# The output projection of a token tile: one block of matmuls behind key tile 6, or three parts behind key tiles 5, 6 and 7

**Profiler page.** The page is one execution under the profiler, slowest core; times in us unless marked ns, Lnnn a source line. Parts: engine busy times, 40 slices in busy tenths (PEclk is TensorE's granted clock), DMA queues, the critical chain, the costliest instruction groups (busy, mean ns, idle before and its releaser), DMA issues.

```text
span 2931.9 us, 57373 instructions
## 1 busy us (share of the span) xinstructions
PE 2833.7 (97%) x15872; PEld 1639.2 (56%) x15872; DVE 2132.2 (73%) x3444; ACT 1766.3 (60%) x3142; POOL 1088.0 (37%) x1534
## 2 busy tenths in 40 slices
PE   7999999999999999999999999999999999999966
PEld 5444455555555555555555555555555555555555
DVE  5565567777777777777777777777777777677767
ACT  3666666666666666666666666666666666666631
POOL 1222233343343343343343343343343343344334
PEclk9999999999999999999999999999999999999987
DMA  5223242332332332332332332332332332222211
GB/s 153 84 78 84 77 110 72 98 96 71 98 96 71 96 97 71 96 97 71 96 98 71 96 90 78 95 98 71 86 106 71 94 98 77 74 77 81 65 56 41
DMA packets 273512, 251.76 MB, mean 86 GB/s; under 512 B 35248, under 2 KB 223792, under 8 KB 273200
## 3 DMA queue, kind: packets, MB, share of 16 engines
q1 hardware_dynamic: 197680, 209.14, 25.5%
q10 hardware_dynamic: 75776, 41.95, 4.8%
HBM read 108.41 MB, written 75.50 MB: 63 GB/s over the span
## 4 chain that ended last, share of the span: by engine, by line
PE 49%; DVE 27%; issue 16%; ACT 3%; POOL 1%; ACTq 1%; DVEq 1%; DMA 1%; SPq 0%; POOLq 0%
PE side L925 18%; PE context L976 17%; PE score L966 13%; DVE neg_max L741 10%; DVE mix L775 4%; ACT e_ring L576 3%; DVE stats L704 3%; DVE mix L780 2%; DVE gate L796 1%; DVE c_hi L695 1%; DVE x L765 1%; POOL v_scaled L441 1%; DVE att L757 1%; PE context L925 1%; DVE att L710 1%
## 5 line engine op out<-in xcount | busy, mean ns | idle before, releaser
L576 ACT ACTIVATE e_ring<-score,neg_max 128x1024 f32<-128x1024 f32 x1024 | 1133.8, 1112 | 769.8 <-DVE neg_max L741 766.7
L741 DVE TENSOR_REDUCE neg_max<-score 128x1 f32<-128x1024 f32 x1024 | 1203.8, 1217 | 267.3 <-PE score L966 267.3
L976 PE MATMUL context<-e_ring,v_scaled 128*64 128x512 f32 x4096 | 992.1, 605 | 24.4 <-POOL v_scaled L441 21.8
L441 POOL TENSOR_TENSOR v_scaled<-v_pair,e_inv 128x128 f32<-128x128 f32 x512 | 207.9, 406 | 1178.2 <-DVE e_inv L746 1145.3
L976 PEld LDWEIGHTS context<-e_ring,v_scaled 128*64 128x64 f32 x4096 | 248.5, 136 | 510.1 <-issue 428.3
L966 PE MATMUL score<-q_hi,k_hi 64*128 64x512 f32 x1024 | 457.6, 447 | 5.6 <-ACT e_ring L576 3.3
L966 PE MATMUL score<-q_hi,kx_hi 64*128 64x512 f32 x1024 | 457.8, 447 | 1.9
L966 PE MATMUL score<-q_lo,k_hi 64*128 64x512 f32 x1024 | 400.4, 391 | 0.0
L966 PE MATMUL score<-q_lo,kx_hi 64*128 64x512 f32 x1024 | 400.3, 391 | 0.0
L966 PE MATMUL score<-q_hi,k_lo 64*128 64x512 f32 x1024 | 399.5, 390 | 0.0
L966 PE MATMUL score<-q_hi,kx_lo 64*128 64x512 f32 x1024 | 399.4, 390 | 0.0
(11 more groups left out here) (158 smaller groups left out, 4864.9 us busy)
## 6 DMA issues: line engine op xcount, KB each, us to landing
kx_hi<-k_hi SPq DMA_DIRECT2D x256, 128.0 KB, 2.3
kx_lo<-k_lo SPq DMA_DIRECT2D x256, 128.0 KB, 2.4
v_pair<-v_scr SPq DMA_DIRECT2D x64, 512.0 KB, 4.0
c_scr<-c_out ACTq DMA_DIRECT2D x64, 512.0 KB, 3.2
c_in<-c_scr SPq DMA_DIRECT2D x64, 512.0 KB, 3.6
v_scr<-v_out SPq DMA_DIRECT2D x60, 512.0 KB, 3.2
w_raw<-in_wqk SPq DMA_DIRECT2D x128, 128.0 KB, 2.6
x_n<-in_x SPq DMA_DIRECT2D x64, 128.0 KB, 2.7
```

The lines of the kernel that those rows point to most:

```text
L441: pool.tensor_tensor(v_scaled[:, kt % 2, :].rearrange("p (h c) -> p h c", h=2), v_pair[:, s.par, kt, :].rearrange("p (h c) -> p h c", h=2) ...
L576: act.activation(e_ring[:, (2 * kt + h) % 4, :], score[h][:, :], ACT.Exp, bias=neg_max[:, kt % 2, h:h + 1], accum_out=e_sum[:, kt % 2, h:h ...
L741: dve.reduce_max(neg_max[:, kt % 2, h:h + 1], score[h][:, :], AX.X, negate=True).then_inc(max_done, 1)
L976: mm = pe.matmul(context[head_rows(h), halves(c)], v_scaled[:, kt % 2, head_rows(h)], e_ring[:, (2 * kt + h) % 4, halves(c)], start=kt == ...
```

**Starting point.**

| what | value |
|---|---|
| median of 3 runs | 2931.98 us |
| profiled execution, its time | 2933.67 us |
| profiled execution, its span | 2931.9 us |
| TensorE matmul (PE) busy | 2833.7 us (97%) |
| VectorE (DVE) busy | 2132.2 us (73%) |
| ScalarE (ACT) busy | 1766.3 us (60%) |
| GpSimd (POOL) busy | 1088.0 us (37%) |
| chain that ended last, by engine | PE 49%, DVE 27%, issue 16%, ACT 3% |
| mean granted TensorE clock | 0.987 |

**Computes.**

```python
x = L0_attn_x                                   # (8, 1024, 256)
# attention: x + layernorm(attn(layernorm(x)))
q = einsum('bsd,hpd->bhsp', x, q_w) + q_b       # 16 heads of 64; k and v alike
scores = einsum('bhqp,bhkp->bhqk', q, k) / sqrt(64)
attn = softmax(scores, axis=2)                  # over the queries
ctx = einsum('bhqk,bhkp->bqhp', attn, v)
out = ctx.reshape(B, S, 1024) @ l_w.T + l_b     # the output projection
# feed-forward: x + layernorm(ffn(layernorm(x)))
r = sigmoid(xr @ W_r); k = xk @ W_k             # xr, xk mix x with the token before
out = r * (square(relu(k)) @ W_v)
```

**Patch.**

`project_out` can now do all 8 groups in one call, as one accumulation of 24 matmuls. In the slot it is called once, behind key tile 6, in place of three calls with 2, 3 and 3 groups behind key tiles 5, 6 and 7. The waits ahead of it and the `att_done` behind it go with it. The calls in `last_slot` stay as they are.

```diff
             def project_out(n, part, odd=0):
                 c_hi, c_lo = context_parts(odd)
-                if part == 0:
+                if part in (0, None):
                     take(SIDE0, (post_step, post_at(n, "bias")))
                     pe.wait_ge(c_lo_done, n + 2)
+                groups = range(PAIRS) if part is None else range(*OUT_PARTS[part])
                 mm = split_product(side[0][:, 0:D],
                                    [(c_hi[:, g, :], c_lo[:, g, :], wl_hi[:, g, :], wl_lo[:, g, :])
-                                    for g in range(*OUT_PARTS[part])], first=part == 0, last=part == 2)
-                if part == 2:
+                                    for g in groups], first=part in (0, None), last=part in (2, None))
+                if part in (2, None):
                     mm.then_inc(att_done, 1)
@@ slot
-                    if kt >= 5 and s.post:
-                        project_out(n, kt - 5)
+                    if kt == 6 and s.post:
+                        project_out(n, None)
```

**Estimate beforehand.** It took a chain of waits alternating in each slot, VectorE at key tiles 0 to 2, then mostly TensorE, as the bound. 1.2 us over 56 slots, 67 us, on 2932 gave 2999 us, range 2965 to 3025.

**Outcome.** New time over old: 1.0189, so slower.

The changed kernel takes 2986.69 us (median of 4 runs, 2986.10 to 2987.87) against 2931.24 us of the kernel before, measured beside it: a ratio of 1.0189 with a 95% interval of 1.0171 to 1.0206, 55 us slower. The forecast was 2999 us with a range of 2965 to 3025.

A forecast was written before the change was run, and what follows sets the result against it.

The forecast's parts named there:

- Where the last part was free: Behind key tile 7, the projection's last part fills 1505.12 to 1506.40 while VectorE waits for the exponentials anyway, costing little.
- What an early `att_done` is worth: At the slot's end, `att_done` and the softmax arrive nearly together; raising `att_done` earlier alone gains at most some 0.1 us.
- The first part's move from key tile 5: The part of key tile 5 moves behind key tile 6; neutral where TensorE runs without waits.
- The cost of the moved matmuls, 1.28 us: The last part's 9 matmuls go ahead of the next slot's first scores, making everything after 1.1 to 1.3 us later.
- The second kind of slot, 1.6 us: In the next slot, key tile 6's block grows by 15 matmuls, about 2 us, less slack: 1.6 us later.
- slack of 0.4 us: At key tile 6 of the next slot, a loop of exponentials left TensorE some 0.4 us of slack.
- The number of slots: The loss was taken as 1.2 us in each of 56 slots, 67 us.
- TensorE's spare time at key tiles 0 to 2: TensorE has time over at key tiles 0 to 2, but it can't be used.

**Why the prediction was right, and which sizes in it were off.**

**The main cause.** The kernel walks in slots, one for each sequence and pair of heads. In a slot TensorE does 24 matmuls of the output projection as side work; behind the last of them it raises `att_done`, and VectorE's bias step in the next slot takes the result up. The last 9 of the 24 projection matmuls now stand ahead of the next slot's first scores on TensorE instead of behind them. VectorE's maxima of those scores had been starting without a wait; now they wait 1.00 us in a slot, and the slot grows from 44.00 to 45.06 us. With these 9 matmuls alone moved ahead the kernel took 2985.2 us; with them alone put back behind those scores, and `att_done` with them, but the other 15 still in one block, 2932.3 us; with 3 of them moved, 2948.2 us; the changed kernel takes 2986.7 us and the kernel before 2931.2 us.

**Where the last part was free.** A slot walks over key tiles 0 to 7. The prediction held that behind key tile 7 the last part of the projection fills a time in which VectorE waits for the exponentials anyway. Right: before the change the part ended at 1506.40 us and the inversion of the sums, which waits for the exponentials, began at 1506.28. The Trainium skill, page "TensorE: Matmul & The Clock Gate", section "Step-by-step: what each phase is for", says that matmuls keep their program order and only weight loads are pulled ahead; the trace agrees, since the scores start right behind the last of the 24 (first score matmul at 1529.55, last projection matmul at 1529.34).

**What an early `att_done` is worth.** The prediction said at most 0.1 us a slot. With the last 9 matmuls between the next slot's first scores and the last weighted product, the projection ended some 2 us ahead of its use and the kernel took 2932.8 us, against 2932.3 with the 9 behind that product: nothing.

**The first part's move from key tile 5.** The prediction called the move of the first 6 matmuls from behind key tile 5 to behind key tile 6 neutral where TensorE runs without waits. Right: with these 6 alone put back the kernel still took 2985.2 us.

**The cost of the moved matmuls, 1.28 us.** The prediction let the next slot's first scores come later by the whole 1.28 us that these 9 matmuls took where they stood, and took 1.2 us. Too large; they cost 1.08 us. The 1.28 us was the whole piece as the chain of waits shows it, and about 0.2 us of that belongs to having a piece of its own: within it matmuls follow each other every 0.12 us, but 0.22 us pass behind its first and 0.20 us between its last and the next scores. TensorE before the change:

```profile
1505.05 0.39 PE L925 MATMUL side<-wl_hi,c_hi 128*128 128x256 f32 x1
1505.27 0.28 PE L925 MATMUL side<-wl_lo,c_hi 128*128 128x256 f32 x1
1505.39 0.28 PE L925 MATMUL side<-wl_hi,c_lo 128*128 128x256 f32 x1
...
1506.11 0.28 PE L925 MATMUL side<-wl_hi,c_lo 128*128 128x256 f32 x1
1506.31 0.50 PE L966 MATMUL score<-q_hi,k_hi 64*128 64x512 f32 x1
```

Added to a piece that is there already, 9 matmuls cost 9 x 0.12 us; pieces of 15 and 24 take 1.98 and 3.06 us. Splitting the same work ahead of the scores into 15 and 9 brought the time up to 2993.5 us. The Trainium skill, page "TensorE: Matmul & The Clock Gate", section "Back-to-back issue gap", gives 262 cycles as the spacing of a matmul of 256 columns taken by itself, an estimate of 0.109 us at 2.4 GHz, which is the clock level here (granted clock 1.00 in this stretch); the trace is near it with 0.12.

**The second kind of slot, 1.6 us.** The prediction held that in every other slot the chain of waits comes over the exponentials and leaves TensorE some slack at key tile 6, and that there the scores come 1.6 us later: 15 more matmuls behind key tile 6, about 2 us, less 0.4 us of slack. This step was wrong. It left out that the block begins earlier, because the 6 matmuls of the first part are gone from key tile 5: in such a slot, read from the bias step that opens it (1506.51 before, 1534.42 after), the block starts at 37.17 us in place of 37.89, takes 1.80 us more, and so the scores come 1.08 us later (40.23 in place of 39.15). Nor was there slack of 0.4 us: 9 matmuls, 1.08 us, lengthened a slot by 1.06 us, and 3 matmuls, 0.36 us, by 0.32. Before the change the first head's scores are complete at 1502.56 and the maxima start at 1502.61; after it, where the maxima do wait for them, 1530.51 and 1530.55. So the maxima had been held by VectorE's preceding step and by the scores almost alike, and this near tie holds in both kinds of slot: the one that was to lose 1.6 us lost 1.08, the other 1.04. That the chain of waits ran over TensorE in one and over VectorE and ScalarE in the next did not make them two kinds. The prediction's sum did not use its 1.6 us either: it took 1.2 us for all slots, while 1.2 and 1.6 in turn give 78 us and 3010. That the forecast came as near as it did is in part luck.

**The number of slots.** The prediction multiplied its 1.2 us by the 56 slots that have a projection and held that TensorE's spare time at key tiles 0 to 2 can't be used. In 48 slots that holds. The last slot of the walk has no next scores to delay. And in the seven slots ahead of it, which have no projection of v, TensorE does use that time: before the change VectorE waited there for the scores of key tile 2 (0.69 us in the slot at 2559.08), and with TensorE's 9 matmuls gone from behind key tile 7 these maxima stand 5.29 us behind the bias step in place of 5.86. So some 0.6 us comes back, and those slots lose only 0.46 us. Together, 48 x 1.06 + 7 x 0.46 = 54 us, where the prediction had 56 x 1.2 = 67. Of the 13 us between them, 48 x 0.14 = 7 are the size of the step, 7 x 0.74 = 5 the seven slots and 1 the last one.

**What to carry to other kernels.**

What this kernel shows: side work on an engine that feeds another one is priced by what stands behind it. Put it behind the instruction that starts the longest chain, not ahead of it, even if the engine is 97% busy. The gap in front of that instruction has a size as well: 9 matmuls too many in it cost 1.06 us a slot, and with all 24 taken out TensorE waited and the slot lost 0.81 us. Finishing a result earlier was worth nothing here, as its consumer still had something else to wait for.

**What the runs showed that I had not expected.**

- A piece of matmuls between two other kinds of matmul costs about 0.2 us beyond its 0.12 us for each matmul (9 matmuls 1.26 us from their start to the start of what follows, 24 matmuls 3.06 us). It shows in the whole kernel: with the same 24 matmuls ahead of the scores, one piece took 2986.7 us and two pieces 2993.5 us, some 0.12 us more for each of 55 slots.
- TensorE at key tiles 0 to 2 looks as if it had time over, but with the block of 24 behind the next slot's first scores it entered a slot 1.26 us late, and the slot grew by 0.81 us.
- The maxima start without a wait before the change, and yet 3 matmuls (0.36 us) more ahead of their scores made them wait 0.26 us. No wait shown in front of an instruction does not mean that its input was early.
